# A four-layer graph kernel whose run-in and run-out become written-out sequences, with its weights prepared in pieces

**Profiler page.** One profiled execution on the slowest core, in us unless ns is written; L12 is line 12 of the kernel. 1 busy time (PEld: TensorE's weight loads), 2 busy tenths in 40 slices (PEclk: granted clock), 3 DMA queues, 4 the chain that ended last, 5 costly groups with the idle time before them and its releaser, 6 DMA issues.

```text
span 1140.5 us, 27652 instructions
## 1 busy us (share of the span) xinstructions
PE 1080.0 (95%) x8816; PEld 992.6 (87%) x8816; DVE 939.6 (82%) x3795; ACT 755.8 (66%) x2381; POOL 445.8 (39%) x746
## 2 busy tenths in 40 slices
PE   4497999999999999999999999999999999999994
PEld 4487999999999999999999999999999999999883
DVE  2667888888888888888888888888888888888763
ACT  2364777766667766666777766677766666777662
POOL 1453334443443444344333444433434344333211
PEclk8698999999999999999999999999999999999997
DMA  6111011111111111111111111111111111100000
GB/s 221 56 40 40 30 39 47 37 42 43 47 33 41 40 38 42 42 47 38 38 38 46 35 42 46 44 32 39 46 38 41 43 47 38 29 24 21 15 15 18
DMA packets 53674, 48.46 MB, mean 42 GB/s; under 512 B 13328, under 2 KB 49040, under 8 KB 53648
## 3 DMA queue, kind: packets, MB, share of 16 engines
q1 hardware_dynamic: 53648, 48.14, 14.2%
HBM read 39.73 MB, written 8.39 MB: 42 GB/s over the span
## 4 chain that ended last, share of the span: by engine, by line
PE 90%; DVE 5%; ACT 2%; issue 1%; DMA 0%; POOL 0%; SPq 0%; ACTq 0%; DVEq 0%; POOLq 0%
PE bank L416 23%; PE bank L418 22%; PE bank L417 22%; PE bank L519 5%; PE bank L535 5%; PE bank L526 5%; PE bank L487 4%; PE bank L637 2%; PE bank L655 1%; PE bank L687 1%; DMA work<-in_L_gnn_W 0%; DVE stats_k L1178 0%; DVE ksum L1159 0%; DVE msum L1053 0%; DVE h_k L1174 0%
## 5 line engine op out<-in xcount | busy, mean ns | idle before, releaser
L715 ACT ACTIVATE work<-bank 128x512 f32<-128x512 f32 x256 | 144.5, 622 | 9.5 <-PE bank L526 8.2
L416 PE MATMUL bank<-xT_h_hi,Wqkv_hi 128*128 128x256 f32 x512 | 149.8, 293 | 0.0
L418 PE MATMUL bank<-xT_h_hi,Wqkv_lo 128*128 128x256 f32 x512 | 144.1, 281 | 0.0
L417 PE MATMUL bank<-xT_h_lo,Wqkv_hi 128*128 128x256 f32 x512 | 143.9, 281 | 0.0
L388 POOL TENSOR_TENSOR ap<-ae,adj1T 128x256 f32<-128x256 f32 x32 | 23.6, 736 | 227.5 <-ACT ae L842 227.5
L782 ACT ACTIVATE work<-bank 128x512 f32<-128x512 f32 x32 | 19.2, 601 | 124.5 <-PE bank L418 124.5
L416 PE MATMUL bank<-Wy_hi,xT_k_hi 128*128 128x258 f32 (+1 forms) x256 | 94.5, 369 | 3.7 <-DVE xT_k_lo L988 1.5
L416 PEld LDWEIGHTS bank<-xT_h_hi,Wqkv_hi 128*128 128x128 f32 x512 | 96.6, 189 | 0.4 <-DVE xT_h_lo L1104 0.2
L417 PEld LDWEIGHTS bank<-xT_h_lo,Wqkv_hi 128*128 128x128 f32 x512 | 96.6, 189 | 0.0
L418 PEld LDWEIGHTS bank<-xT_h_hi,Wqkv_lo 128*128 128x128 f32 x512 | 96.5, 188 | 0.0
L418 PE MATMUL bank<-Wy_hi,xT_k_lo 128*128 128x258 f32 (+1 forms) x256 | 88.4, 345 | 0.0
(11 more groups left out here) (213 smaller groups left out, 4034.3 us busy)
## 6 DMA issues: line engine op xcount, KB each, us to landing
x0T<-in_x_T SPq DMA_DIRECT2D x32, 256.0 KB, 2.6
x<-in_x SPq DMA_DIRECT2D x32, 256.0 KB, 2.7
adj<-in_adj_rows SPq DMA_DIRECT2D x64, 128.0 KB, 2.0
out<-y SPq DMA_DIRECT2D x32, 256.0 KB, 2.2
adj0T<-in_adj_T SPq DMA_DIRECT2D x32, 128.0 KB, 2.2
adj1T<-in_adj_T SPq DMA_DIRECT2D x32, 128.0 KB, 2.0
work<-in_L_gnn_W_qkv SPq DMA_DIRECT2D x1, 1536.0 KB, 9.9
mrow<-in_nodemask SPq DMA_DIRECT2D x32, 32.0 KB, 2.4
```

The source lines that it names most:

```text
L416: pe.matmul(o, lhs[0], rhs[0], start=first, stop=False, skip_group_check=skip)
L417: pe.matmul(o, lhs[0], rhs[1], start=False, stop=False, skip_group_check=skip)
L418: return pe.matmul(o, lhs[1], rhs[0], start=False, stop=last, skip_group_check=skip)
L715: return act.activation(dst, src, ACT.Copy)
```

**Timings so far.**

| | before |
|---|---|
| median of 3 runs | 1143.49 us (1141.51 to 1143.96) |
| profiled execution | 1142.3 us, span 1140.5 us |
| TensorE matmul busy | 1080.0 us (95%) |
| VectorE busy | 939.6 us (82%) |
| ScalarE busy | 755.8 us (66%) |
| GpSimd busy | 445.8 us (39%) |
| mean granted TensorE clock | 0.978 |
| TensorE's share of the chain that ended last | 90% |

**Task.**

```
L0: relu([x, (adj @ x) / max(deg, 1e-6)] @ W.T)
L1: w = adj * exp(q @ k.T);  (w / sum(w)) @ v                 # q, k, v: x @ W.T + b
L2: 8 heads of 64: attn = 0.33*softmax(mask(q @ k.T / 8)) + 0.33*adj + 0.33*exp(-adj)
    (attn @ v) @ W_out + b_out                                # masked by nodemask
L3: t = adj * exp(leaky_relu(s_j + s_i + ab, 0.2)), rows normalised
    relu(x @ Wk0 + (t @ x) @ Wk1 + (t @ t @ x) @ Wk2 + sum(bk))
```

**Modification.** The step's operations keep their names, their arithmetic and, in the loop, their order on each engine; the loops have the same bounds. What was `if on(op): ...` becomes one function for each operation. Run-in and run-out are sequences of calls, one for each engine, in which operations of different pairs are mixed in another order than the loop's, with waits written beside the calls. The waits that follow from other waits are left out, and some semaphores with them. The preparation of weights is split (`hiM` to `hiH` on ScalarE, `loM` to `loO` on VectorE), and four low parts (`loQ`, `loK`, `loW`, `loH`) are on GpSimd. The weight loads are issued in between the first loads of data.

```diff
-        def program(engine, name, step, setup=None):
-            prologue = DEPTH[name] + 1
-            for t in range(prologue):
-                step(t)
-                if t == 0 and setup:
-                    setup()
-            with engine.Fori(prologue, pairs) as t:
-                step(t)
-            for t in range(pairs, pairs + DEPTH[name]):
-                step(t)
...
+            do_Lx0T(0); dWm(); dWp(); do_LadjT0(0); dWq(); do_Lx0T(1); dWh(); do_Lmask(0); do_LadjT0(1); do_Lx0(0); dWa()
+            do_Ladj3(0); do_Lx0T(2); dWk(); do_LadjT0(2); do_Ladj2(0); do_Lx0(1); do_Lx0T(3); do_LadjT1(0); do_LadjT0(3)
...
+            def loQ():
+                low(Wqkv, wqkv_in[:, :, 0], (every, every, 0), "hiQ").then_inc(S["weights_pool"], 1)
...
+            def loH():
+                for i in range(2):
+                    low(Wy01, wk3_in[:, i], (every, every, slice(i * D, (i + 1) * D)), "hiH")
+                low(Wy2, wk3_in[:, 2], (every, every, slice(0, D)), "hiH").then_inc(S["weights_pool"], 1)
...
+            ident_setup(); do_mXlo(1); pool.wait_ge(S["mE1"], 1); do_mAlo(1); do_mXlo(2); pool.wait_ge(S["mE1"], 2); do_mAlo(2)
+            do_mR(1); loQ(); pool.wait_ge(S["in_a"], 16 * LOADS["a"]); pool.wait_ge(S["mL1"], 2); do_x1b(1); do_mXlo(3)
+            pool.wait_ge(S["aGT"], 1); do_mAlo(3); pool.wait_ge(S["aGT"], 1); do_exs(1); do_mR(2); do_aP(1); do_aPlo(1); loK()
+            do_mXlo(4); do_aRs(1); loW(); do_aP(2); do_x1b(2); do_aPlo(2); do_mR(3); pool.wait_ge(S["in_h"], 16 * LOADS["h"])
...
+            pRow(); pe.wait_ge(S["weights_lo"], WEIGHT["loM"]); pe.wait_ge(S["mXlo"], 1); do_mW1(1)
+            pe.wait_ge(S["weights_lo"], WEIGHT["loM"]); do_mW0(1); pCol(); pe.wait_ge(S["mAlo"], 1); do_mA1(1); do_mA0(1); pA()
+            pe.wait_ge(S["mH1"], 1); pe.wait_ge(S["mXlo"], 2); do_mW1(2); do_mW0(2); pe.wait_ge(S["ident"], 3)
+            pe.wait_ge(S["mL1"], 2); do_aXT(1); do_mA1(2); do_mA0(2); pe.wait_ge(S["weights_lo"], WEIGHT["loP"])
+            pe.wait_ge(S["aXlo"], 1); do_aG(1); pe.wait_ge(S["weights_lo"], WEIGHT["loV"]); do_aV(1); do_aS(1)
+            pe.wait_ge(S["mH1"], 2); pe.wait_ge(S["mXlo"], 3); do_mW1(3); pe.wait_ge(S["mN"], 2); do_aXT(2); do_mW0(3)
+            pe.wait_ge(S["aPlo"], 1); pe.wait_ge(S["aXlo"], 2); do_aPV0(1); do_aPV1(1); pe.wait_ge(S["aXlo"], 2); do_aG(2)
+            do_mA0(3); do_mA1(3); do_aV(2); do_aS(2); pe.wait_ge(S["mH2"], 3); do_x2T(1); do_mW1(4)
+            pe.wait_ge(S["weights_pool"], WEIGHT["loK"]); do_k0(1); pe.wait_ge(S["weights_pool"], WEIGHT["loQ"]); do_q1(1)
...
+            with pe.Fori(5, pairs) as t:
+                do_k1(t - 2); pe.wait_ge(S["ek0"], t - 2); do_q0(t - 2); do_aPV1(t - 1); do_aPV0(t - 1)
...
+            do_q1(31); do_v1(31); do_S1(31); do_kXT(30); do_S0(31); pe.wait_ge(S["aN"], 32); do_x2T(32); pe.wait_ge(S["kXlo"], 30)
...
+            do_q1(32); do_v1(32); do_S1(32); do_kXT(31); do_S0(32); pe.wait_ge(S["kXlo"], 31); do_y20(31)
...
+            do_Ty1(31); do_Ty0(31); do_out1(32); do_out0(32); do_TT1(31); do_TT0(31); do_kXT(32); pe.wait_ge(S["kXlo"], 32)
+            do_y21(32); do_y20(32); do_ksj(32); pe.wait_ge(S["kylo1"], 32); do_y010(32); do_kT(32); do_y011(32); do_Ty0(32)
+            do_Ty1(32); do_TT0(32); do_TT1(32)
...
+            loM(); do_mL1(1); do_mL0(1); dve.wait_ge(S["mA0"], 1); do_mH1(1); dve.wait_ge(S["mH1"], 1); do_mH2(1); loP(); do_mN(1)
+            do_mL1(2); do_mL0(2); loV(); do_aXlo(1); dve.wait_ge(S["mA0"], 2); do_mH1(2); dve.wait_ge(S["mH1"], 2); do_mH2(2)
```

More of the change, by code:

```diff
@@ L410, in _, with before, ident_setup @@
-            program(pool, "gpsimd", step)
+            def before(op, n, step=1):
+                if not isinstance(n, int) or n > 1:
+                    pool.wait_ge(S[op], step * (n - 1))
+            def ident_setup():
+                pool.memset(ident[:], 0.0).then_inc(S["ident"], 1)
+                pool.memset(minus_half[:], -0.5)
+                pool.memset(minus_one[:], -1.0)
+                pool.memset(eps_ln[:], EPS_LN)
+                pool.memset(ones[:], 1.0).then_inc(S["ident"], 1)
+                pool.wait_ge(S["ident"], 1)
+                pool.affine_select(out=ident[:], in_=ident[:], compare_op=ALU.not_equal, fill=1.0, base=0,
+                                   pattern=[[-1, 128]], channel_multiplier=1).then_inc(S["ident"], 1)
+                pool.wait_ge(S["ident"], 3)
@@ L710, in _, with transposes, node_part, mean_weights @@
-            program(pe, "tensor", step)
+            def transposes(name, src):
+                b = bank_of(name).rearrange("p (c g n) -> p c g n", c=C, g=G)
+                for c in range(C):
+                    for g in range(G):
+                        mm = pe.transpose(b[:, c, g], src[:, g, c * 128:(c + 1) * 128], ident[:])
+                return mm
+            def node_part(s, c, g):
+                return part(xT[s], slice(None), c, slice(g * N, (g + 1) * N))
+            def mean_weights(g):
+                for c in range(C):
+                    mm = product3(bank_of(f"m{g}")[:], node_part("m", c, g), part(Wm, every, c), c == 0, c == C - 1)
+                return mm
@@ new lines, in heads_values, with heads_out @@
+            def heads_values(g):
+                b = bank_of(f"PV{g}")
+                for m in range(HEADS // 2):
+                    for odd in range(2):
+                        h = 2 * m + odd
+                        mm = pe.matmul(b[64 * odd:64 * odd + 64, m * N:(m + 1) * N],
+                                       hv[:, g, h * DH:(h + 1) * DH], pT[:, g, 4 * odd + m],
+                                       start=True, stop=True)
+                return mm
+            def heads_out(g):
+                for m in range(INNER // 128):
+                    mm = product3(bank_of("out")[:, g * D:(g + 1) * D], part(oT, every, g, m), part(Wo, every, m),
+                                  m == 0, m == INNER // 128 - 1)
+                return mm
@@ new lines, in hop_two, with hops_zero_one, hop @@
+            def hop_two(g):
+                for c in range(C):
+                    mm = product3(bank_of(f"y2{g}")[:, 0:D + 2], node_part("k", c, g), part(Wy2, every, c), c == 0, c == C - 1)
+                return mm
+            def hops_zero_one(g):
+                for c in range(C):
+                    mm = product3(bank_of(f"y01{g}")[:], node_part("k", c, g), part(Wy01, every, c), c == 0, c == C - 1)
+                return mm
+            def hop(g, columns, features):
+                return product3(bank_of(f"y01{g}")[:, columns], part(kT_, every, g), part(features, every, g), first=False, skip=True)
@@ new lines, in do_aXT, with do_aG, do_aV @@
+            def do_aXT(n):
+                transposes("aXT", x1).then_inc(S["aXT"], 1)
+            def do_aG(n):
+                for o in range(C):
+                    for c in range(C):
+                        mm = product3(bank_of("aG")[:, o * G * N:(o + 1) * G * N], part(A, every, c, slice(o * 128, (o + 1) * 128)),
+                                      part(xT["a"], every, c), c == 0, c == C - 1)
+                mm.then_inc(S["aG"], 1)
+            def do_aV(n):
+                for g in range(G):
+                    for c in range(C):
+                        mm = product3(bank_of("aV")[:, g * D:(g + 1) * D], node_part("a", c, g), part(Wv, every, c), c == 0, c == C - 1)
@@ new lines, in do_aS, with do_aPV0 @@
+            def do_aS(n):
+                pe.wait_ge(S["aGT"], n)
+                for g in range(G):
+                    for c in range(C):
+                        mm = pe.matmul(bank_of("aS")[:, g * N:(g + 1) * N], x1T[:, c, g * N:(g + 1) * N], GT[:, c, g * N:(g + 1) * N],
+                                       start=c == 0, stop=c == C - 1)
+                mm.then_inc(S["aS"], 1)
+            def do_aPV0(n):
+                product3(bank_of("aPV0")[:, 0:D + 2], part(aP, every, 0), part(av, every, 0)).then_inc(S["aPV0"], 1)
@@ new lines, in do_aPV1, with do_x2T, do_k0, do_k1 @@
+            def do_aPV1(n):
+                pe.wait_ge(S["aPlo"], n)
+                product3(bank_of("aPV1")[:, 0:D + 2], part(aP, every, 1), part(av, every, 1))
+            def do_x2T(n):
+                transposes("x2T", x2).then_inc(S["x2T"], 1)
+            def do_k0(n):
+                pe.wait_ge(S["hXlo"], n)
+                heads_qk("k0", 1, 0).then_inc(S["k0"], 1)
+            def do_k1(n):
+                heads_qk("k1", 1, 1)
+            def do_q0(n):
+                heads_qk("q0", 0, 0).then_inc(S["q0"], 1)
@@ new lines, in do_ev0, with do_ev1, do_ex, do_E00 @@
+            def do_ev0(n):
+                copy(hv[:, 0], bank_of("v0")[:]).then_inc(S["ev0"], 1)
+            def do_ev1(n):
+                copy(hv[:, 1], bank_of("v1")[:]).then_inc(S["ev1"], 1)
+            def do_ex(n):
+                act.wait_ge(S["Ladj2"], 16 * n)
+                act.activation(ex[:], adj2[:], ACT.Exp, scale=-1.0)
+            def do_E00(n):
```

(220 more changed lines are left out.)

1417 lines of the change are left out of this document (554 added, 863 removed), and 13 rows, old and new, of tables (BANK, CLAIMED, PRODUCTS).

**Outcome.** The edit cost 0.64% of the run time.

| | before | after |
|---|---|---|
| median of 5 runs each | 1143.69 us (1141.51 to 1143.96) | 1150.49 us (1148.67 to 1153.89) |
| profiled execution, its span | 1142.3 us, 1140.5 us | 1150.49 us, 1148.1 us |
| TensorE matmul busy | 1080.0 us | 1088.7 us |
| mean granted TensorE clock | 0.978 | 0.977 |

The ratio after to before is 1.0064, with a 95% interval of 1.0043 to 1.0084: the kernel became slower by about 7 us. TensorE is busy for 8.7 us more, with the same products but for eight small ones of the set-up: the changed kernel takes the columns of two vectors in one product (8808 matmul instructions in its trace, 8816 before).

What follows compares the result with a forecast made beforehand. TensorE was taken to bound the kernel in the loop, which keeps its time, so gains lie in the ends: 1143.5 - 21 (run-in) - 3 (run-out) = 1119.5 us, range 1109 to 1132.

Steps and rivals of the forecast that it cites:

- 21 us from the run-in: Run-in: gains of 1, 8.0, 4 and 6 us on TensorE's four long waits, plus 2 us from the clock.
- 3 from the run-out: Run-out: 3 us of the three waits for normalised x3, which sum to 6.4 us, the longest 4.7.
- The loop should keep its time: Loop: TensorE is busy for all 800 us in the middle and the order stays, so no time changes.
- The way to be slower that the forecast named: Loop: changed waits stall each of 27 steps 1 us; with the gain halved to 12, 1158.5 us; chance of slower 0.06.
- Products of the next pair now fill the earlier ones; I take 3 us: Run-out: earlier waits for normalised x3 are filled, the last pair's chain stays; 3 us gained.
- The 8.0 us stands behind the low part of the head weights, which now goes to GpSimd; I take all of it: Run-in: TensorE's wait for the low part of the values goes entirely, 8.0 us gained.
- 6 us for the x2 transposes: Run-in: the 7.0 us wait before the x2 transposes stands behind the hop weights, which move; 6 us gained.
- 19 us for four of them: Run-in: 1 us for the first weight, 8.0 for the values' low part, 4 for the first normalised pair, 6 before x2 transposes.
- With fewer gaps I give 2 us back: Run-in: TensorE ran at 0.57 of its clock in one stretch; fewer gaps there gain 2 us.

**Why the prediction was wrong.**

The forecast was 1119.5 us, 24 us faster: 21 us from the run-in and 3 from the run-out. The change measured 1150.49 us, 7 us slower. The main cause of the loss is the order of the run-out: with the new run-in in front of the old loop and run-out the kernel took 1140.77 us (ratio 0.9982), with the new run-out as well 1150.49 (1.0064). So the new run-out costs 0.8%, about 9 us, where a gain of 3 was forecast. The larger part of the miss is in the run-in, which brings 2 us where 21 were forecast. Two steps failed, then: the sign of the run-out, and the sum of waits in the run-in.

- **"The loop should keep its time": right.** TensorE is busy for 800.00 us of 800, a step takes 32.96 us before and after, and in the two traces the loop ends within 0.05 us of where it did. The way to be slower that the forecast named, a stall of 1 us in each of the 27 steps, did not come. Changed waits did cost time, but outside the loop.

- **"Products of the next pair now fill the earlier ones; I take 3 us" (run-out): wrong in sign, one of the two steps that failed.** The long wait of TensorE for the last pair's normalised x3 stayed as forecast (4.7 us, now 4.6). But I read only which waits could go, and not what each wait in the new sequences stands for. With semaphores dropped, some waits are proxies: they name a later instruction than the one whose result is needed. Scores of pair 30 wait for a ScalarE instruction two places behind the copy they read; TensorE stood for 2.0 us and then did the scores at a lower clock (granted 0.60), in 3.28 us in place of 2.06. With the product that this copy reads put first again, the first step of the run-out (from one pair's last product to the next pair's) fell from 36.01 to 32.77 us and the kernel's ratio from 1.0064 to 1.0033. And a sum on VectorE waits for a product that follows the one it reads; VectorE stood for 2.88 us. With that wait on the product itself, and the statistics of the next pair ahead of the sum's own as before, the third step fell from 28.39 to 26.48 us and the ratio to 1.0011. The intervals of these ratios overlap from one to the next; the steps in the traces carry the reading. Some 3 us remain between this and the old run-out (1.0011 against 0.9982). They lie mostly in the first step, 32.78 us against 30.19, of which about 0.7 us is moved work; what makes up the rest is open.

- **"The 8.0 us stands behind the low part of the head weights, which now goes to GpSimd; I take all of it", and 6 us for the x2 transposes likewise: the waits named went as forecast, and the price of the new place was left out.** The low parts of the head and hop weights went from VectorE to GpSimd. The 8.0 us fell to 0.4, and the 7.0 us of the x2 transposes of pair 2 went to nothing. But GpSimd's subtraction of 128x1024 takes 2.34 us, and the pair of normalising instructions that runs beside it on VectorE takes 2.74 and 2.95 us instead of 0.73. TensorE's waits of 5.6 and 4.9 us stand behind those two. With the four low parts on VectorE and all else as changed, the kernel took 1143.80 us (ratio 1.0007, so 6.5 us less), and the waits of 5.6, 4.9 and 3.8 us became 4.0, 0.9 and 2.8. Part of the 4.9 us is a proxy wait too: x2 was there 2.97 us before the transposes started, which waited for an instruction three places behind it. What that wait alone costs was not run. The Trainium skill, page "SBUF — State Buffer", section "Who interferes with whom", says that VectorE in a 2-port mode contends with GpSimd for a shared pair of SBUF ports, and that whoever issues first holds the pair for the whole instruction while the other blocks. The trace agrees as to the order of issue: GpSimd's subtraction starts 0.07 us ahead at 28.29 us and ends at 30.63, and VectorE's pair ends at 31.10 us, just behind it. Which mode VectorE's instruction was in, no run here shows.

- **Adding up single waits as if each were saved (run-in): the larger step that failed.** Each wait was priced by itself, 19 us for four of them, and the four did lose 20.5 us (4.0, 7.6, 2.0 and 7.0, where 1, 8, 4 and 6 were forecast). When TensorE, which works in order, is let through a wait earlier, it meets the next unfinished result. All idle time in the first 160 us fell by only 5.1 us, because other waits grew by 15.4 us: 4.9 us for x2 of pair 1, 3.8 and 1.5 us for a low part of x2, and smaller ones.

- **"With fewer gaps I give 2 us back" (clock): wrong.** The granted clock over the first 160 us is 0.89 in both traces, 34.1 us of it at 0.50, the lower of the two levels. In this time TensorE was busy for 17.1 us before and 24.1 us after. So idle time that went away came back as products at the lower clock: TensorE's busy time up to 160 us rose by 5.1 us with the same instructions done (868 against 876, eight of the set-up having been joined with others). With the four low parts on VectorE the clock in this stretch was 0.94, and 957 instructions were done.

With both ends mended (the two proxy waits of the run-out gone and the low parts on VectorE) the kernel took 1136.21 us, ratio 0.9944, 6.4 us faster than before. The idea of the change held, then, at about a quarter of its forecast size.

**What to carry to other kernels.**

Before a hand-written order is costed, go through its waits one by one: what does it read, which instruction does the wait name, and what stands between the two on that engine? A semaphore that is saved can cost time when the order around it is changed. Moving work to an engine with idle time is not free when that engine and the critical one hold each other up: look at the duration of the critical engine's instructions beside it. And the gain of several gaps in one run-in is the change in total idle time, not the sum of the waits that go, and it is worth the less while the clock stays down.

**What was not expected of the hardware.**

GpSimd and VectorE held each other up in both directions. Before, with a 128x3072 subtraction on VectorE at 48.41 us (3.35 us long), GpSimd's small subtraction of 128x256 took 3.32 us; after, the same form takes 0.72 us at 86.59:

```profile
86.59 0.72 POOL L322 TENSOR_TENSOR aP_lo<-ap,aP_hi 128x256 fp32r<-128x256 f32 x1 [1.30 <-ACT aP_hi L727]
87.27 3.77 POOL L283 TENSOR_TENSOR Wy_lo<-stage,Wy_hi 128x512 fp32r<-128x512 f32 x3
```

And beside the second of these lines, four VectorE instructions that take 1.14 us together elsewhere took 2.27:

```profile
89.45 2.27 DVE L1157 SCALAR_TENSOR_TENSOR work<-work,hr,mix 128x128 f32<-128x128 f32 x4
```

How much the engines held each other up differed between executions of the same run-in. In one of five the pair of instructions for x2 took 1.90 us in place of 2.94 or 2.95, TensorE's wait there was 0.8 us in place of 4.9, and the loop was left at 1021.97 us, 4.2 to 5.4 us earlier than in the other four.

The clock did not answer to total idle time alone: 38.27 and 33.19 us of PE's idle time in the first 160 us went with the same 0.89, and the change's run-in in front of the old loop had 0.90 with 33.36 us idle (160 - 126.64). With 27.91 us idle (160 - 132.09) it was 0.94. The runs of the new kernels also spread wider than those of before (1137.82 to 1143.45 us for the run-in alone, 10 runs, against 1140.53 to 1144.25 in 25 runs).
